# Where batch 0's last transposes and output statistics stand in a macaron block (FFN, attention, FFN)

### What is the reference?

```python
x = x + 0.5 * ffn(layernorm(x))        # first FFN
x = x + attn_block(layernorm(x))       # attention block, has a second norm inside
x = x + 0.5 * ffn(layernorm(x))        # second FFN, same weights

def ffn(x):
    hidden = silu(x @ W1.T) * (x @ W3.T)
    return fwht(hidden) @ W2.T

def attn_block(x):
    h = norm(x) * gamma + beta
    query, key, linear, pre = split(h @ expand.T)      # 32, 32, 512, 512 columns
    geglu = linear * gelu(pre)
    local, value = geglu[..., :256], geglu[..., 256:]
    scores = query @ key.T / sqrt(32) + causal_position_bias
    attn = softmax(scores) @ value
    return x + concat([local, attn]) @ project.T
```

### Which lines change?

In the list of steps, batch 0's first two `t` steps of the second FFN stand behind batch 1's second `loc` step, not ahead of it, and the last two stand together behind the second `vw`. VectorE takes the statistics of batch 0's output tiles 0 and 1 after the second score of batch 1, and those of tile 2 after the fourth, not at once after each tile's sum. Tile 3 stays as it was.

```diff
@@ steps(), attention()
-                + out[:2] + score[1][:2] + out[2:3] + score[1][2:] + out[3:] + val[1] + pt[1] + t[0][:2] + loc[1][1:]
-                + vw[1][:1] + t[0][2:3] + vw[1][1:2] + t[0][3:] + vw[1][2:])
+                + out[:2] + score[1][:2] + out[2:3] + score[1][2:] + out[3:] + val[1] + pt[1] + loc[1][1:] + t[0][:2]
+                + vw[1][:2] + t[0][2:] + vw[1][2:])
@@
+STATISTICS_AFTER = {("out", 0, 0, 0): (), ("out", 0, 0, 1): (), ("out", 0, 0, 2): (),
+                    ("score", 0, 1, 1): (("out", 0, 0, 0), ("out", 0, 0, 1)), ("score", 0, 1, 3): (("out", 0, 0, 2),)}
@@ VectorE's program
-                if kind == "out":
-                    tile_statistics("ffn1", s)
+                for m in STATISTICS_AFTER.get(s, (s,) if kind == "out" else ()):
+                    tile_statistics("ffn1", m)
```

### Where does the old version spend its time?

How to read it: one execution, slowest core, us unless ns; L and a number is a source line. 1 busy time by engine, 2 the same in 40 slices (tenths; PEclk the granted TensorE clock), 3 DMA queues, 4 the chain that set the end, 5 groups by cost and what they waited for, 6 DMA issues and landing times.

```text
span 200.0 us, 2981 instructions
## 1 busy us (share of the span) xinstructions
PE 193.4 (97%) x1033; PEld 163.4 (82%) x1033; DVE 132.8 (66%) x306; ACT 96.1 (48%) x189; POOL 51.5 (26%) x58
## 2 busy tenths in 40 slices
PE   7799999999999999999999979999999999999994
PEld 2698887888888888888998858998888888888894
DVE  3748777997879977688699677593773532355522
ACT  2458463869318762687755666312563201433200
POOL 4259795000469900499000200002000000000000
DMA  5990000062000020000200000000000011000011
GB/s 149 343 337 27 0 0 2 0 243 102 0 0 0 3 52 0 2 2 3 52 0 3 0 2 0 3 0 2 0 0 3 0 52 52 0 3 0 0 52 52
DMA packets 4830, 7.72 MB, mean 39 GB/s; under 512 B 848, under 2 KB 3280, under 8 KB 4560
## 3 DMA queue, kind: packets, MB, share of 16 engines
q1 hardware_dynamic: 4368, 7.15, 10.6%
q10 hardware_dynamic: 448, 0.39, 0.7%
HBM read 5.97 MB, written 1.05 MB: 35 GB/s over the span
## 4 chain that ended last, share of the span: by engine, by line
PE 93%; DVE 3%; DMA 1%; ACT 1%; issue 0%; DVEq 0%; ACTq 0%
PE ring L1000 55%; PE acc L1000 35%; PE acc L1040 2%; DMA residual<-x_in 1%; DVE hidden_T L815 1%; DVE bn L731 1%; PE acc L1158 1%; PE acc L1048 1%; DVE gated L809 0%; ACT hidden_T L576 0%; DVE probs_T L935 0%; DVE mean_var L734 0%; DVE normed_T L839 0%; DVE residual L895 0%; ACT normed_T L618 0%
## 5 line engine op out<-in xcount | busy, mean ns | idle before, releaser
L1000 PE MATMUL ring<-normed_T,w_split 128*128 128x512 f32 (+1 forms) x408 | 90.4, 379 | 0.3 <-DVE normed_T L839 0.3
L1000 PEld LDWEIGHTS ring<-normed_T,w_split 128*128 128x128 f32 x408 | 72.6, 188 | 14.6 <-issue 1.1
L569 ACT ACTIVATE gated<-ring 128x512 f32<-128x512 f32 x40 | 23.8, 597 | 52.3 <-PE ring L1000 50.9
L1000 PE MATMUL acc<-w_split,hidden_T 128*128 128x512 f32 (+1 forms) x247 | 45.4, 334 | 0.0
L809 DVE TENSOR_TENSOR gated<-gated,ring 128x512 f32<-128x512 f32 x34 | 23.3, 686 | 30.5 <-PE ring L1000 30.2
L1000 PEld LDWEIGHTS acc<-w_split,hidden_T 128*128 128x128 f32 x247 | 38.4, 189 | 5.6 <-DVE w_split L929 0.4
L815 DVE TENSOR_TENSOR hidden_T<-gated,hidden_T 128x512 fp32r<-128x512 f32 x32 | 23.2, 726 | 1.8 <-ACT hidden_T L576 1.4
L576 ACT ACTIVATE hidden_T<-gated 128x512 fp32r<-128x512 f32 x32 | 20.1, 628 | 5.9 <-DVE gated L809 5.5
L1000 PE MATMUL ring<-normed_T,expand_split 128*128 128x512 f32 x96 | 22.9, 392 | 0.0
L1000 PEld LDWEIGHTS ring<-normed_T,expand_split 128*128 128x128 f32 x96 | 17.7, 188 | 3.6
L886 DVE TENSOR_TENSOR residual<-residual,acc 128x256 f32<-128x256 f32 x24 | 10.0, 415 | 15.2 <-PE acc L1000 15.1
(11 more groups left out here) (91 smaller groups left out, 192.7 us busy)
## 6 DMA issues: line engine op xcount, KB each, us to landing
raw<-w_in SPq DMA_DIRECT2D x7, 256.0 KB, 3.9
w_raw<-expand_in SPq DMA_DIRECT2D x1, 1152.0 KB, 5.2
w_raw<-w_in SPq DMA_DIRECT2D x1, 1024.0 KB, 7.2
out<-residual SPq DMA_DIRECT2D x8, 128.0 KB, 1.7
residual<-x_in SPq DMA_DIRECT2D x6, 128.0 KB, 6.7
w_raw<-proj_in SPq DMA_DIRECT2D x1, 512.0 KB, 6.1
normed<-normed SPq DMA_DIRECT2D x4, 128.0 KB, 2.2
residual<-x_in ACTq DMA_DIRECT2D x2, 128.0 KB, 2.9
```

Source lines behind the costliest of these rows:

```text
L569: nc.scalar.activation(gated[:, n % GATE_BUFS], ring_bank(s), ACT.Silu if s[0] == "up" else ACT.Gelu).then_inc(act_ready, 1)
L1000: return nc.tensor.matmul(out, stationary, moving, start=start, stop=stop)
```

### How fast was the old version?

| | |
|---|---|
| time, median of 3 (lowest to highest) | 201.76 us (201.73 to 201.9) |
| time of the profiled execution | 201.78 us |
| its span in the profile | 200.0 us |
| PE matmul busy | 193.4 us (97%) |
| PE weight loads busy | 163.4 us (82%) |
| DVE (VectorE) busy | 132.8 us (66%) |
| ACT (ScalarE) busy | 96.1 us (48%) |
| POOL (GpSimd) busy | 51.5 us (26%) |
| chain that ended last | PE 93%, DVE 3%, DMA 1%, ACT 1% |

### Faster or slower?

Faster: a run takes 0.79% less time than it did.

| | before | after |
|---|---|---|
| time, median of 4 runs | 201.75 us (201.67 to 201.9) | 200.22 us (199.91 to 200.38) |
| profiled execution | 201.78 us, span 200.0 | 199.91 us, span 198.2 |

The ratio is 0.9921, with a 95% interval of 0.9906 to 0.9936: 1.5 us less, and by the interval 1.3 to 1.9 us. The time lies inside the range that was predicted.

A forecast was written before the change was run, and what follows sets the result against it. The prediction took TensorE to bound the kernel, its matmuls busy 97% of the span. It summed 0.45 + 1.1 - 0.3 = about 1.3 us won, for 200.45 us, range 199.8 to 201.2.

The forecast's parts named there:

- TensorE's gaps set the gain: Whole kernel: TensorE's matmuls are busy 97% of the span, so the change is worth what it removes from TensorE's gaps.
- all of it reaches the end: Behind the second FFN's first product: nothing hangs on anything but TensorE's order, so the gain of about 1.3 us reaches the end.
- The gap at the scores: Batch 1's scores: VectorE reads the first two over a microsecond earlier, the gap goes, about 0.45 us of matmul time won.
- The waits at the transposes: First two transposes: their waits of 0.62 and 0.50 us, 1.1 us, are hidden under the local projection started right behind `pt`.
- What comes back: Behind the projection: VectorE's ordered work delays the fourth transpose and third value product, a net loss of about 0.3 us.
- The new wait of the fourth transpose: Fourth transpose: waits an estimated 0.8 us for the bank that the second transpose's low part frees on VectorE.
- The waits that the stretch had before: Stretch behind the projection, before the change: about 0.7 us of waits of its own, set against the new ones.
- The strongest way to a slower kernel: Fourth transpose, last two value products, FFN's first product: each waits, 2 us in all, about 202.2 us; slower given 0.05.

### Why was the prediction right?

**The main cause.** TensorE bounds this kernel and takes its steps in a fixed order. Before the change it stood idle at two places, for PSUM banks that VectorE had not yet read: 1.63 us in front of batch 0's first two transposes and about 0.5 us at batch 1's scores. With batch 1's second local projection put ahead of the first two transposes and nothing else changed, the kernel took 200.63 us against 201.86 us (ratio 0.9939), as much as with the whole new order (200.55 us, 0.9941). With the statistics of the output tiles moved and nothing else, it took 201.2 us (0.9972). Multiplied, 0.9972 and 0.9941 give 0.9913, inside the interval of the whole change (0.9906 to 0.9936, measured 0.9921); in the traces, where the stretches are read from start to start, 0.53 + 1.13 = 1.66 us is what the whole change wins.

**That TensorE's gaps set the gain, and that all of it reaches the end: right.** From the second FFN's first product to the last matmuls TensorE took 72.59 us before and 72.60 us after, so what was won ahead of it reached the end whole.

**The gap at the scores, put at about 0.45 us: right, a little low.** The fourth score and the output tile behind it waited for the banks of batch 1's first two scores, which VectorE read only after two tiles' statistics. Weight loads idled 0.40 + 0.16 = 0.56 us; the stretch from the first scores to the first value projection shrank by 0.52 us, from 5.27 to 4.75. Counted from the first scores, VectorE read the first of them 1.28 us sooner; over a microsecond was forecast. A likely objection was that TensorE would only arrive earlier at the next wait. It did not come true: with the statistics alone moved, the waits at the transposes were 0.63 and 0.49 us, as before. VectorE's work on the transposed exponentials starts from a gate that itself waits for TensorE's last value projection (0.59 us of wait in the trace before, 0.38 us with the statistics moved), so it shifts with TensorE.

**The waits at the transposes, put at 1.1 us: right in kind, mis-sized.** The step was that batch 1's second local projection, which needs none of the awaited banks, goes ahead of batch 0's first two transposes and "the 1.1 us is hidden under it". That figure was the idle time on the matmul rows, 0.62 + 0.50 us. The real hole is larger. Before, the projection began 3.00 us after the first transpose of the exponentials (114.08 to 117.08). With the projection moved ahead it begins 1.01 us after. The two transposes that stood between take 0.36 us where they run without a wait (four matmuls, 117.19 to 117.55 in the trace after). So 3.00 - 1.01 - 0.36 = 1.63 us were idle. The weight loads' rows of the kernel before had said so, 0.86 + 0.73 = 1.59 us:

```profile
115.95 0.20 PEld L1040 LDWEIGHTS acc<-const,normed 128*128 128x128 f32 x2 [0.86 <-DVE probs_T L935]
116.88 0.20 PEld L1040 LDWEIGHTS acc<-const,normed 128*128 128x128 f32 x2 [0.73 <-DVE probs_T L935]
```

The matmul rows show less of a wait than there was; their ends are modelled. The Trainium skill, page "Perfetto Trace Analysis", section "Tensor Engine Instruction (MATMUL, LD_WEIGHTS)", says that the profiler estimates the end of a TensorE instruction instead of observing it. The traces agree: the same hole is 1.12 us on the matmul rows, 1.59 us on the weight loads and 1.63 us from start to start.

**What comes back, put at about 0.3 us net: right in kind, also too small.** The step was that VectorE works in order behind the projection: the gate (0.69 us, the product of the projection's two halves), after ScalarE's copy its low part, and only then the second transpose's low part, for whose bank the fourth transpose waits. It was added up as 0.8 us at the fourth transpose and 0.2 to 0.4 us at the third value product, less about 0.7 us of waits that the stretch had before; that makes 0.3 to 0.5 us, and the sum took the low end. From the projection to the second FFN's first product TensorE took 123.68 - 117.08 = 6.60 us before, and 121.79 - 114.34 = 7.45 us after with two more transposes in it, 0.36 us: 0.49 us come back. The new wait of the fourth transpose came as foretold: 0.72 us on the weight loads. The third value product showed no wait with a releaser. The waits that the stretch had before were put too high: the weight loads show one, of 0.35 us, at the last value product, and not 0.7 us:

```profile
122.86 0.77 PEld L1000 LDWEIGHTS acc<-proj_split,hidden_T 128*128 128x128 f32 x6 [0.35 <-DVE normed_T L843]
```

Starts on TensorE account for the whole 0.49 us. From the third transpose to what follows it, 0.13 us before (120.65 to 120.78) and 0.86 us after (119.07 to 119.93); from the fourth, 0.16 us (121.58 to 121.74) and 0.33 us (119.93 to 120.26); from the last two value products to the second FFN's first product, 1.94 us (121.74 to 123.68) and 1.53 us (120.26 to 121.79). That is 0.73 + 0.17 - 0.41 = 0.49 us; the projection and the first two value products took the same time in both traces, within 0.01 us. The two errors, what was hidden and what came back, partly cancel: 1.63 - 0.49 = 1.14 us, where 1.1 - 0.3 = 0.8 us was forecast. The sum, 1.3 us, was therefore low against 1.66 us in the traces and 1.5 us in the times, but inside the range. The strongest way to a slower kernel, waits of 2 us in all at the fourth transpose, the last two value products and the second FFN's first product, did not come: of these only the fourth transpose shows a wait, of 0.72 us.

**That the last two transposes now stand together: no part of it that shows.** With the projection ahead and the last two transposes left between the value products as before, the stretch from the transposes of the exponentials to the second FFN's first product is 8.45 us; with them together, and the statistics as before, it is 8.47 us.

**Half the move is not half the gain.** With the projection put between batch 0's first two transposes, and nothing else changed, the kernel took 201.46 us against 201.86 us (ratio 0.9987, interval 0.9972 to 1.0002). In the trace one wait of 0.63 us stayed and one of 0.49 us came behind the projection, about as large as with the whole new order (0.48 us; all three on the matmul rows). From start to start 0.74 us of waiting was hidden, against 1.63 us, and 0.33 us came back, against 0.49 us. The stretch from the transposes of the exponentials to the second FFN's first product was 0.41 us shorter, against 1.15 us with the projection ahead of both.

### What carries over to other kernels?

Where the bounding engine works through a fixed list and a step waits for a buffer that another engine is about to free, put a step ahead of it that needs none of these buffers; and count what its own results then make the other engine do first, since here the new wait was just as long when only half of the old one was covered. On the engine that frees the buffers, do first what frees one and then what only a later stage needs. Size a hole in a stream of matmuls from the starts of the instructions around it, or from the idle time of the weight loads.

### What did the runs show that was not expected?

- A hole of 1.63 us between matmuls, from start to start, reads as 1.12 us of idle time on the matmul rows and as 1.59 us on the weight loads.
- Operations of VectorE that follow each other start sooner than their durations say: in the trace after, one of 0.69 us began at 118.85 and the next at 119.46, 0.61 us later. Handovers between engines take a little more than they say: ScalarE's copy began 0.73 us after the gate of 0.69 us, and the low part 0.66 us after that copy of 0.63 us. Along the chain behind the projection the two cancel: the durations, 3.12 + 0.69 + 0.63 + 0.69 = 5.13 us, put the second transpose's low part 0.01 us later than it began (119.46 - 114.34 = 5.12 us). So this chain is not why the wait of the fourth transpose was 0.72 us and not the estimated 0.8 us; that difference stays open.
- The start of the program moves by more than one of the two gains that were looked for: batch 1's first scores began at 103.11 to 103.68 us in the six traces, with the same TensorE instructions ahead of them. The stretches measured from there agreed to 0.02 us wherever the kernels have the same steps in them.
